# First combining stage: normalization and table store in five groups between the gathers

## The edit

In the first combining stage each turn adds EPS to its own five variances as soon as they are there, and ScalarE takes the roots of five at a time. The normalization of a block of turn t-1 is placed behind the statistics of the same block of turn t; the five blocks of the last turn are normalized after it. SyncE stores the table in five DMAs of five blocks (640 KB) each. The turns of this stage are written out in place of a hardware loop over turns 1 to 4. The second combining stage does what it did.

```diff
--- before.py
+++ after.py
@@ -1228,6 +1228,8 @@
                                 at_least(dve, s_agg, (t - 1) * RG + (b + 1))
                                 dve.nop(nofuse=True)
                                 dve.bn_stats(st6[:, b, :], r).then_inc(s_bn, 1)
+                                if m == 0 and t > 0:
+                                    post_dve(dve, ch, post, t - 1, b)
                                 if beta_sb is not None:
                                     dve.tensor_tensor(rows(resid, n), rows(resid, n), beta_sb[:, :], ALU.add)\
                                         .then_inc(post["beta"], 1)
@@ -1238,16 +1240,21 @@
                             dve.bn_aggr(agg[:, b, :], st6[:, b, :]).then_inc(s_agg, 1)
                         dve.wait_ge(s_agg, t * RG + RG)
                         dve.tensor_copy(stats[:, ds(t * RG, RG), :], agg[:, :, :]).then_inc(s_cp, 1)
+                        if m == 0:
+                            dve.wait_ge(s_cp, t + 1)
+                            v = stats[:, t * RG:(t + 1) * RG, 1]
+                            dve.tensor_scalar(v, v, EPS, None, ALU.add).then_inc(post["var"], 1)
 
                     if m == 1:
                         dve.wait_ge(post["w"], 32)
-                    if to_tokens:
+                    if m == 0:
                         for t in range(NB // RG):
-                            turn(t, t % 2)
-                    else:
-                        turn(0)
-                        with dve.Fori(1, NB // RG) as t:
                             turn(t)
+                        for b in range(RG):
+                            post_dve(dve, ch, post, NB // RG - 1, b)
+                        return
+                    for t in range(NB // RG):
+                        turn(t, t % 2)
                     dve.wait_ge(s_cp, NB // RG)
                     dve.tensor_scalar(stats[:, :, 1], stats[:, :, 1], EPS, None, ALU.add).then_inc(post["var"], 1)
                     dve.wait_ge(post["root"], 1)
@@ -1343,16 +1350,27 @@
             p = {k: new_sem(f"post0_{k}") for k in ("var", "root", "ln", "tab")}
             return p
 
-        def post0_dve(dve, ch, p):
-            ln_rows_dve(dve, p["ln"])
+        def post0_dve(dve, ch, p, g, b):
+            if b == 0:
+                dve.wait_ge(p["root"], g + 1)
+                ch.link(dve.reciprocal(stats[:, g * RG:(g + 1) * RG, 1], stats[:, g * RG:(g + 1) * RG, 1]))
+            n = g * RG + b
+            dve.tensor_scalar(rows(acc, n), rows(resid, n), stats[:, n:n + 1, 0], stats[:, n:n + 1, 1],
+                              ALU.subtract, ALU.mult).then_inc(p["ln"], 1)
 
         def post0_act(act, p):
-            ln_root_act(act, p["var"], p["root"], 1)
+            for g in range(NB // RG):
+                act.wait_ge(p["var"], g + 1)
+                v = stats[:, g * RG:(g + 1) * RG, 1]
+                act.activation(v, v, ACT.Sqrt).then_inc(p["root"], 1)
 
         def post0_sp(sp, p, fetch_rows):
-            sp.wait_ge(p["ln"], NB)
-            sp.dma_start(table_view(tab[1]), acc[:, 0:NB * D].rearrange("p (t d) -> p t d", d=D)).then_inc(p["tab"], 16)
-            sp.wait_ge(p["tab"], 16)
+            for g in range(NB // RG):
+                a, e = g * RG, (g + 1) * RG
+                sp.wait_ge(p["ln"], e)
+                sp.dma_start(table_view(tab[1])[:, a:e, :], acc[:, a * D:e * D].rearrange("p (t d) -> p t d", d=D))\
+                    .then_inc(p["tab"], 16)
+            sp.wait_ge(p["tab"], 16 * NB // RG)
 
         moe_combine(0, post0_dve, post0_act, post0_sp, post0_sems, False)
```

## The computation

```python
x = x + _L0_gnn_ref(_layernorm(x), src, dst, edge_weight, W, b)
x = x + _L0_ffn_ref(_layernorm(x)[None], Wg, bg, W1, b1, W2, b2)[0]   # 8 experts, top 2
x = x + _L1_gnn_ref(_layernorm(x), edge_index, ...)                   # reads x[src], sums by dst
x = x + _L1_ffn_ref(_layernorm(x)[None], ...)[0]                      # 16 experts, top 2

def _layernorm(x, axis=-1, eps=1e-05):
    m = jnp.mean(x, axis=axis, keepdims=True)
    v = jnp.var(x, axis=axis, keepdims=True)
    return (x - m) / jnp.sqrt(v + eps)
```

## Where the time went without the edit

| what | value |
| --- | --- |
| time, median of 3 runs | 3407.23 us (3405.73 to 3408.51) |
| the profiled execution | 3407.12 us, span 3405.3 us |
| TensorE / TensorE weight load busy | 2386.6 us (70%) / 1463.6 us (43%) |
| VectorE busy | 1671.1 us (49%) |
| ScalarE busy | 824.8 us (24%) |
| GpSimd busy | 2064.4 us (61%) |
| mean granted TensorE clock | 0.805 of full speed |

### Its profile

The page is one execution under the profiler, slowest core; times in us unless marked ns, Lnnn a source line. Parts: engine busy times, 40 slices in busy tenths (PEclk is TensorE's granted clock), DMA queues, the critical chain, the costliest instruction groups (busy, mean ns, idle before and its releaser), DMA issues. The chain is left out here.

```text
span 3405.3 us, 62985 instructions
## 1 busy us (share of the span) xinstructions
PE 2386.6 (70%) x7686; PEld 1463.6 (43%) x7687; DVE 1671.1 (49%) x4726; ACT 824.8 (24%) x3018; POOL 2064.4 (61%) x2135
## 2 busy tenths in 40 slices
PE   2998666666666999980366666799566667569980
PEld 1444334333354676660233333344333334456650
DVE  8778455555562222224455555421555555543338
ACT  1444333333321222220122222211222222102220
POOL 3777677777676777776477777400677777114430
PEclk9999777777766999995577777899677776569995
DMA  1100144444212111112434444200333333122122
GB/s 55 40 2 2 57 126 129 154 129 129 77 40 82 34 33 32 33 28 78 142 117 130 129 129 129 60 19 20 103 105 117 105 117 105 61 98 63 63 67 100
DMA packets 133715, 275.93 MB, mean 81 GB/s; under 512 B 48273, under 2 KB 78587, under 8 KB 130182
## 3 DMA queue, kind: packets, MB, share of 16 engines
q0 software_dynamic: 91616, 195.37, 19.7%
q1 hardware_dynamic: 35302, 72.96, 6.0%
q10 hardware_dynamic: 6720, 6.77, 0.6%
HBM read 237.86 MB, written 37.09 MB: 81 GB/s over the span
## 5 line engine op out<-in xcount | busy, mean ns | idle before, releaser
L632 POOL DMA_INDIRECT seg_table_G<-table,wbuf x1248 | 1184.0, 949 | 656.2 <-issue 357.0
L727 PE MATMUL bank<-seg_table_G,seg_table_hot 128*128 x2640 | 1047.8, 542 | 684.5 <-DVE seg_table_hot L666 476.0
L727 PEld LDWEIGHTS bank<-seg_table_G,seg_table_hot 128*128 128x128 f32 x2640 | 593.7, 254 | 1138.8 <-issue 1064.7
L711 ACT ACTIVATE seg_table_wl<-wbuf,minus 128x1 f32 x1320 | 377.9, 294 | 844.8 <-SPq L617 616.8
L673 DVE TENSOR_TENSOR wbuf<-wbuf,bank 128x256 f32 (+1 forms) x1320 | 556.0, 421 | 20.3 <-PE bank L727 4.7
L666 DVE TENSOR_SCALAR seg_table_hot<-iota_row,seg_table_wl 128x128 f32<-128x128 f32 x880 | 260.5, 296 | 480.0 <-ACT seg_table_wl L711 474.7
L197 POOL DMA_INDIRECT records<-rec,pos_dst x416 | 404.9, 973 | 126.8 <-issue 126.8
L1101 ACT ACTIVATE ff_hT<-bank,ff_b 128x128 f32<-128x128 f32 x704 | 194.5, 377 | 642.5 <-PE bank L1060 642.5
L1068 PE MATMUL bank<-wbuf,ff_hT 128*128 x1408 | 327.2, 382 | 7.5 <-ACT ff_hT L1101 3.5
L1050 PE MATMUL bank<-wbuf,ff_xT 128*128 x704 | 328.6, 603 | 1.6 <-DVE ff_xT L1114 1.4
L356 PE MATMUL bank<-wbuf 128*128 128x416 f32 x768 | 280.5, 526 | 52.1 <-ACT wbuf L322 52.1
(11 more groups left out here) (230 smaller groups left out, 1795.3 us busy)
## 6 DMA issues: line engine op xcount, KB each, us to landing
seg_table_G<-table,wbuf POOLq DMA_INDIRECT x1248
wbuf<-in_m_w SPq DMA_DIRECT2D x8, 2048.0 KB
wbuf<-in_m_w SPq DMA_DIRECT2D x16, 1024.0 KB
slots_y<-ff_y SPq DMA_DIRECT2D x56, 128.0 KB
records<-rec,pos_dst POOLq DMA_INDIRECT x416
table<-wbuf SPq DMA_DIRECT2D x2, 3200.0 KB
tokens_x<-wbuf ACTq DMA_DIRECT2D x10, 640.0 KB
cb_Y<-tokens_y SPq DMA_DIRECT2D x5, 1280.0 KB, 6.3
```

The lines of the kernel that those rows point to most:

```text
L632: pool.indirect_dma_start(G[:, a:a + D], None, table[:, :], bass.IndirectOffsetOnAxis(recs[:, t + 1, 0:1].bitcast(i32), 0))\
L711: act.activation(wl[:, b, 1:2], r[:, 2:3], ACT.Identity, bias=minus[:, ds(blk[j], 1)]).then_inc(s_wl, 1)
L727: pe.matmul(banks[b][:, 0:WIDE], hot[:, b, :], G[:, ds(at[j], WIDE)], start=True, stop=True)\
```

## Measured

The edit saved 0.71% of the run time.

| what | value |
| --- | --- |
| time, median of 6 runs | 3383.15 us (3380.31 to 3386.07) |
| the kernel before, 6 runs beside it | 3407.28 us (3405.73 to 3408.51) |
| ratio, 95% interval | 0.9929 (0.9916 to 0.9942) |
| the profiled execution | 3386.07 us, span 3384.3 us |
| VectorE / GpSimd busy | 1670.5 us (49%) / 2065.2 us (61%) |

The kernel is 24.1 us faster, 0.7%. Busy times hardly change; the time left the end of one stage.

A forecast was written before the change was run, and what follows sets the result against it. GpSimd's gathers, then normalizations and one store with nothing overlapping, were taken to lie on the path setting the end; the shortened tail starts the next phase near 1627.5 instead of 1647.77 us, 20.3 us earlier, giving 3387 us, range 3382 to 3393.

The forecast's parts named there:

- GpSimd paces the gathers and the added VectorE work fits between them: First combining stage: 50 gathers make some 62 us; twenty normalizations, about 10 us, fit into waits; gathers end when they did.
- one more normalization ahead of the last statistics adds 0.4 us: Behind the last statistics, 1618.74 us before, one more normalization of the fourth group adds 0.4 us.
- the way from the last statistics to the first of the last normalizations takes about 1.5 us: Stage's tail: EPS, root and reciprocal again take about 1.5 us before the last five normalizations.
- the five last normalizations take 2.3 us: Stage's tail: without the register work that spaced them at 0.64 us, they take about 2.3 us, ending near 1622.9 us.
- the last store takes 4.5 us on the line through 1280 KB and 3200 KB: End of the stage: from 6.3 us for 1280 KB and 11.83 us for 3200 KB, 640 KB take 4.5 us.
- the phases behind only shift: After the stage: the next phase starts near 1627.5 us, 20.3 us earlier; it and those behind it stay as they are.
- stores and VectorE might slow each gather by 0.5 us and turn the result round: During the gathers: the stage loses 25 us, gains 20; kernel about 3412 us; chance of slower by over 0.2%: 0.02.

## Looking back

### Why the prediction was right, and what in it missed

The kernel became faster because work that ran behind the gathers, with nothing beside it, was taken off that tail or made shorter in it: the normalizations of 25 blocks and the store of the table. From the last statistics to the next phase's first load it took 29.0 us and takes 6.9 us. Measured from the first gather on, the stage shrank from 95.3 to 73.95 us, 21.4 us; the forecast was 20.3 us for it and 3387 us for the kernel, the measurement 3383.15 us, within the range of 3382 to 3393 us, though near its edge: three of the six runs lie below it, at 3380.3 to 3380.9 us. By the experiments the 21.4 us are made of three parts, each as the length of the stage:

| kernel | time, median us | stage us | less by |
| --- | --- | --- | --- |
| before (14 runs) | 3406.61 | 95.3 | |
| only the loop over the normalizations written out | 3398.26 | 87.6 | 7.7 |
| also 20 normalizations between the gathers, turns written out, one store | 3394.21 | 81.3 | 6.3 |
| the change: also five stores, four of them issued before the last group is normalized | 3384.52 | 73.9 | 7.4 |

The second step bundles the move of 20 normalizations with turns written out and statistics finished turn by turn. The move alone accounts for nearly all of it: the tail holds 6.5 us less of normalizations (8.17 less 1.71 us), and the gathers take 0.5 us more. Writing the turns out was not tried alone.

- That GpSimd paces the gathers and the added VectorE work fits between them: held. Twenty normalizations went in, and the stage's gathers took 62.2 us from first to last in place of 61.3. The forecast had them end when they did; 0.9 us is what it missed. With one store in place of five it was 61.8 us, and in a second execution of the changed kernel 62.0 us, so 0.2 to 0.4 us are the stores' and 0.5 us come without them.
- That one more normalization ahead of the last statistics adds 0.4 us: from the last block's statistics to the copy that ends the last turn it added 0.2 us (1617.57 to 1618.69, where it was 1617.82 to 1618.74).
- That the way from the last statistics to the first of the last normalizations takes about 1.5 us: it took 0.9 us (1618.69 to 1619.57) where it took 1.5 us before (1618.74 to 1620.22). Root and reciprocal of five values are shorter (0.21 and 0.19 us for 0.23 and 0.32 us), and the 0.48 us of idle time ahead of the first normalization are gone. With the loop alone written out the way is 1.03 us (1618.39 to 1619.42), so most of this too belonged to the loop.
- That the five last normalizations take 2.3 us: this term was mis-sized. They take 1.71 us, 0.34 us each. The forecast subtracted the register work between them but kept each one at its 0.41 us and more; written out they overlap. For all 25 this is worth 7.5 us (8.17 in place of 15.7 us), over a third of the stage's gain, and it has nothing to do with the gathers: the kernel before with that loop alone written out took 3398.26 us. The forecast had it inside its sum without setting it apart, and told the gain as one of moving work.
- That the last store takes 4.5 us on the line through 1280 KB and 3200 KB: it took 4.25 us (1621.31 to 1625.56). Through this point and the 11.85 us of 3200 KB the line is about 2.35 us and 3.0 us for each 1000 KB. The Trainium skill, "DMA: Bandwidth & Descriptors", section "Anatomy of one DMA — SWDGE (gpsimd) path", has about 2.0 us fixed and the bytes at 436 GB/s; by that fit 640 KB would be an estimated 3.5 us and 3200 KB 9.5 us. Both measured times are longer (these stores are issued by SyncE and written to DRAM; the page's fit is for GpSimd's path), so the measurement decides: the fixed part is near the page's, and the rate is lower, about 345 GB/s by the line and 348 GB/s in the middle of the 3200 KB store of the kernel before (1640 to 1645 us). Two points make a line whatever the shape; the 6.3 us of the 1280 KB loads lie within 0.2 us of it.
- That the phases behind only shift: held in kind, since the next graph phase began 22.2 us earlier and the first store of its successor 21.8 us earlier (2218.5 to 2196.7). The rest between the 21.4 us of the stage and the 24.1 us of the medians lies within the scatter of both kernels: 3404.4 to 3412.2 us in 14 runs of the one before, 3380.3 to 3387.3 us in ten of the changed one. Two executions of the changed kernel, 3381.02 and 3386.07 us, have the same stage of 73.9 us and differ by 3.9 us in the second round's experts. A second set of four runs gave 22.1 us.
- That stores and VectorE might slow each gather by 0.5 us and turn the result round: this did not come about; the stretch was 0.9 us for all 50. The stores did delay the data of some gathers: the longest took 4.2 us from issue to landing, where none took more than 2.8 us without stores among them. The gathers behind them were issued all the same.

The sum came closer than its terms. The gathers' 0.9 us were more than made good by four terms that were each set too high: 0.5 us from the last gather to the last statistics, 0.6 us on the way to the last normalizations, 0.6 us in those and 0.25 us in the last store. That only 1.1 us were left between the forecast and the stage is in part luck.

What overlap alone gives depends on what is already done. With the loop written out and five stores placed behind the gathers, the kernel took 3390.88 us and the stage 81.1 us; moving all of it between the gathers then brought another 7.2 us. Against the kernel with the loop alone written out (stage 87.6 us), cutting the store into five had already brought 6.5 us behind the gathers, through the earlier start.

### What to carry to other kernels

Work behind a stage that another engine paces is worth moving into that engine's shadow, but first ask what the tail costs by its form: here over a third of the gain was a loop of 25 small operations that ran at 0.64 us each and runs at 0.33 us written out, with nothing moved. Splitting a store moves its bytes no faster (12.06 us from first issue to the end for five issued 1.6 us apart, 11.83 us for one); it pays only through the pieces that start earlier, and the end then shows the last piece alone, 4.25 us. To judge a change of 20 us in an execution of 3400 us, measure the stage from its own first instruction: in two executions it repeated within 0.1 us, while they differed by 5 us as a whole.

### What was not expected of the hardware

- GpSimd's issue of a gather is not quite independent of what else runs. In the kernel before, no gather after the first takes more than 0.96 us. With normalizations between them and the turns written out, one in each of three turns takes about 1.1 us even without any store there (1.10, 1.10 and 1.09 us with a single store at the end, at 1583.04, 1595.70 and 1608.36 us). With the stores, some more take 1.01 to 1.05 us: five in one execution, four in the other, in which only two took 1.1 us. Lines of the timeline of the changed kernel, all gathers of one turn that were long:

```profile
1580.39 1.10 POOL L1199 DMA_INDIRECT cb_Y<-slots_y,cb_idx  x1 [0.30 <-issue]
...
1584.31 1.02 POOL L1199 DMA_INDIRECT cb_Y<-slots_y,cb_idx  x1 [0.31 <-issue]
1585.63 1.02 POOL L1199 DMA_INDIRECT cb_Y<-slots_y,cb_idx  x1 [0.30 <-issue]
```

  What lengthens them was not tried; the normalizations and the written-out turns came together in every kernel that shows it.
- The changed kernel's times lie between 3380.3 and 3387.3 us in ten runs, and the stage repeats to 0.1 us in the two that were profiled; 3.9 us of the difference between two profiled executions arise in one later stage that the change does not touch.
